# A WKV recurrence and mixture-of-LoRA layer on one core: both tiles of x turned by DMA, the norms a quarter forward, one numerator left to POOL

## The chip, the cores and the metric

The kernel runs on one core of a Trainium2 chip. The metric is the device time of one execution in microseconds. The engines are PE (TensorE), DVE (VectorE), ACT (ScalarE), POOL (GpSimd) and SP (SyncE, which issues every DMA here).

## The reference

The inputs are x and ctx, both (64, 256, 1024) in fp32, and the weights of two layers. Cut to what matters:

```python
k = layernorm(x); v = ctx                 # batch by batch: T = 256 steps in time, C = 1024 channels
# the wkv recurrence over time, for each batch and channel:
y_t = (A*p + E*v_t) / (A*q + E)           # E = exp(u + k_t - o'), A = exp(o - o'), p, q: decayed sums of the past
x1  = x + y
xn  = layernorm(x1).reshape(-1, 1024)
out = xn @ W.T                            # 1024 x 1024
probs = softmax(xn @ gate_w.T)            # 8 experts, the best 2 are kept, weights renormalised, times 16
h   = einsum('th,erh->etr', xn, A)        # rank 16 for each expert
lora = einsum('etr,eor->to', h * wmat, B)
result = x1 + out + lora
```

## The kernel before

One batch (256 rows of time, two tiles of 128, j = 0 and 1) enters in each step. 67 steps run; a step has four quarters, q = 0 to 3, and works on three batches at once: the recurrence of batch s, the residual and second norm of batch s-1, and the big product ("ffn") of batch s-2. Every engine has its own hand-written order in a function `step(s)`, and engines meet only at semaphores. `steps` writes steps -1 to 2 as straight code, steps 3 to 62 as a loop of six iterations of ten steps, and the rest as straight code. SP's program is straight code throughout.

- **First norm** (ACT, `first_norm`, L451): five passes over a tile of x leave exp(normalised x) in `e_nat`. SP moves it quadrant by quadrant with sixteen DMAs (`move_e`, L302) to `e_quad`; DVE transposes it in blocks (`turn`, L727) to `e_t`, and ctx to `v_t`, two channel groups in each quarter.
- **Recurrence**: POOL makes `ek` (e times a growth table) and `ekv` (times v). DVE makes decayed sums of both by scans (`sums`, L748): `q_ps` and, for odd quarters, `p_ps` in PSUM; for even quarters the sum of ekv goes to `past_sb` in SBUF. DVE adds the present to the denominator (`with_present`, L758), and in odd quarters to the numerator as well. In even quarters POOL makes the numerator with two instructions (L379, L391). ACT takes the reciprocal as exp(-ln) (L493, L495), POOL multiplies (`quotient`, L383) into `y_t`.
- **Residual**: PE transposes `y_t` into `yx_ps` (`turn_y`, L570), tile 0 in q=1 and tile 1 in q=2. DVE adds x (`residual`, L773). ACT normalises (`second_norm`, L466) into `xn`, tile 0 in q=2 and tile 1 in q=3.
- **xn turned and split** into a high and a low fp16 part, `x_hi` and `x_lo` in `x_parts`. Tile 0: PE transposes the fp32 tile in q=3 (`turn_x`, L583), ACT takes the high part out of PSUM (`high_x`, L510), DVE the rest (`low_x`, L781). Tile 1: ACT makes the high part (`half_x`, L483), POOL the rest (`rest_x`, L398) at the start of the next step, and SP turns both by two transposing DMAs (`turn_second`, L311).
- **Product** (PE): `project` (L592) makes hidden values and logits in `hl_ps`, tile 0 at the start of q=0, tile 1 at the start of q=2; `main` (L610) 96 products of 128x512 per step, hi*hi, hi*lo, lo*hi; `lora` the last six. DVE picks the experts from `hl_ps` (max, max_index, the copy of the two expert numbers at L809, weights), makes `hw` (L821), PE turns it (`turn_hw`, L605), ACT and DVE split it, and DVE evacuates `out_ps` onto x (`evacuate`, L766). SP stores the tile.

Of the kernel before, what the change touches and what calls it, by code (L numbers as in the profile page):

```python
# [49 lines left out]
P = 128  # L50
# [45 lines left out]
def wkv_ffn(nc, x, ctx_in, w, u, W, gate_w, A, B, out):  # L96
# [19 lines left out]
    def steps(eng, step):  # L116

        for s in range(-1, 3):
            step(Batch(None, s, NB))
        with eng.Fori(0, (NB - 4) // UNROLL) as i:  # L120
            for k in range(UNROLL):
                step(Batch(i, 3 + k, NB))
        for s in range(NB - 1, NB + 3):
            step(Batch(None, s, NB))

    with ExitStack() as stack:
# [6 lines left out]
        def sem(name):  # L133
# [22 lines left out]
        x_half = sb("x_half", [P, 2, H], F16)  # L156
# [40 lines left out]
        b_rows = sb("b_rows", [P, NE, CH * R])  # L197
# [21 lines left out]
            x_turned hi_ready lo_ready half_ready rest_ready x_moved hl_ready top_ready index_ready number_ready top_scaled e2_ready log_sum first_ready second_ready mixed  # L219
# [7 lines left out]
        MOVED = 16 * QUADS * QUADS  # L227
        stored = [S["stored0"], S["stored1"]]
# [43 lines left out]
        def _(sp):  # L272
# [38 lines left out]
            def turn_second(b):  # L311

                wait(sp, S["out_summed"], b.ago(1).count(4, 4))
                for part, ready in enumerate(("half_ready", "rest_ready")):
                    wait(sp, S[ready], b.count(1, 1))
                    sp.dma_start_transpose(x_parts[:, part, 1], x_half[:, part]).then_inc(S["x_moved"], 16)

            def step(s):
                if s.ago(-1).real:
                    load_x(s.ago(-1), 1)  # L320
                if s.ago(3).real:
                    store(s.ago(3), 1)
                if s.ago(2).real:
                    turn_second(s.ago(2))
                if s.ago(-1).real:
                    wait(sp, S["v_turned"], s.count(PAIRS, 0))
                    load_ctx(s.ago(-1))
                    move_e(s.ago(-1))
                if s.ago(2).real:
                    store(s.ago(2), 0)  # L330
                if s.loop is None and s.number == 1:
                    sp.wait_ge(S["set_split"], SETUP)
                if s.ago(-2).real:
                    load_x(s.ago(-2), 0)

# [3 lines left out]
            move_e(Batch(None, 0, NB))  # L339

# [6 lines left out]
        def _(pool):  # L347
# [12 lines left out]
            def keys(b, q):  # L360
# [22 lines left out]
            def quotient(b, q):  # L383

                if q % 2:
                    wait(pool, S["num_ready"], b.count(PAIRS, q + 1))
                else:
                    half = b.count(PAIRS // 2, q // 2 + 1)
# [9 lines left out]
            def rest_x(b):  # L398

                wait(pool, S["half_ready"], b.count(1, 1))  # L400
                nc.gpsimd.tensor_tensor(x_half[:, 1, :], xn[:, 1, :], x_half[:, 0, :], ALU.subtract).then_inc(S["rest_ready"], 1)
# [15 lines left out]
        def _(act):  # L417
# [48 lines left out]
            def second_norm(b, j):  # L466
# [3 lines left out]
                if j == 0:  # L470
                    wait(act, S["x_turned"], b.ago(1).count(2, 2))
                else:
                    wait(act, S["rest_ready"], b.ago(1).count(1, 1))
# [9 lines left out]
            def half_x(b):  # L483

                wait(act, S["xn_ready"], b.count(2, 2))
                wait(act, S["x_moved"], b.ago(1).count(32, 32))
                nc.scalar.activation(x_half[:, 0, :], xn[:, 1, :], ACT.Copy).then_inc(S["half_ready"], 1)
# [22 lines left out]
            def high_x(b, j, h):  # L510
                wait(act, S["x_turned"], b.count(2, h + 1))
                nc.scalar.activation(x_hi[:, j, HC * h:HC * h + HC, :],
                                     yx_ps[h][:, :].rearrange("p (c t) -> p c t", c=HC),
                                     ACT.Copy).then_inc(S["hi_ready"], 1)

            def step(s):
                ffn = s.ago(2)
                for q in range(4):
# [26 lines left out]
        @block.tensor  # L545
        def _(pe):
# [23 lines left out]
            def turn_y(b, j, h):  # L570
# [3 lines left out]
                if j == 0:  # L574
                    wait(pe, S["lo_ready"], b.ago(1).count(2, h + 1))
# [7 lines left out]
            def turn_x(b, j, h):  # L583

                wait(pe, S["xn_ready"], b.count(2, j + 1))
                wait(pe, S["x1_ready"], b.count(4, 2 + h + 1))
                for c in range(HC):
                    k = HC * h + c
                    mm = nc.tensor.transpose(yx_ps[h][:, c * P:c * P + P], xn[:, j, k * P:k * P + P], ident[:, :])
                mm.then_inc(S["x_turned"], 1)  # L590

            def project(b, j):  # L592

                if j == 0:
                    wait(pe, S["lo_ready"], b.count(2, 2))
                else:
                    wait(pe, S["x_moved"], b.count(32, 32))
# [30 lines left out]
            def step(s):  # L628
# [3 lines left out]
                for q in range(4):  # L632
# [24 lines left out]
        def _(dve):  # L657
# [123 lines left out]
            def low_x(b, j, h):  # L781
                at = x_lo[:, j, HC * h:HC * h + HC, :]
                wait(dve, S["hi_ready"], b.count(2, h + 1))
                nc.vector.tensor_tensor(at, yx_ps[h][:, :].rearrange("p (c t) -> p c t", c=HC),  # L784
                                        x_hi[:, j, HC * h:HC * h + HC, :], ALU.subtract).then_inc(S["lo_ready"], 1)

# [4 lines left out]
            def step(s):  # L791
                ffn = s.ago(2)
                for q in range(4):
# [46 lines left out]
                    early = s.real and not ffn.real  # L840
# [18 lines left out]
                    if s.real:  # L859
                        wait(dve, S["ekv_ready"], n)  # L860
                        if o == 0:
                            wait(dve, S["num_added"], s.count(PAIRS // 2, j))
                        sums(p_ps if o else past_sb, ekv, q, S["p_ready"], expert_numbers)
# [4 lines left out]
                    if s.real and o == 1:  # L868
# [3 lines left out]
                    if q == 1 and s.ago(1).real:  # L872
                        residual(s.ago(1), 0, 0)
                        residual(s.ago(1), 0, 1)
                    if q == 3 and s.ago(1).real:
# [37 lines left out]
```

## Time and profile before

| what | value |
|---|---|
| median of 3 runs | 2020.77 us (2020.55 to 2021.95) |
| the profiled execution | 2020.35 us, its span 2018.5 us |
| PE busy | 1896.5 us, 94% |
| DVE busy | 1897.9 us, 94% |
| ACT busy | 1634.0 us, 81% |
| POOL busy | 1426.0 us, 71% |
| DMA queue of SP | 307.39 MB, 58.7% of 16 engines |

The span runs from the first to the last instruction of the profiled execution; its own time is 1.85 us longer. Busy shares are averages over setup, loop and tail. Matmuls are pipelined and overlap, so a busy PE need not be at its peak; the distance between the starts of its instructions tells its pace.

### The profile page before, as it was taken

How to read it: one execution, taken by the hardware profiler on the slowest of the kernel's cores; microseconds unless marked ns; L12 is line 12 of the kernel's file. 1: busy time of each engine (PE TensorE's matmuls, PEld its weight loads, DVE VectorE, ACT ScalarE, POOL GpSimd, SP SyncE). 2: the span in 40 equal slices, each digit the busy share in tenths (PEclk: the TensorE clock that was granted, in tenths of full speed). 3: DMA queues.
4: the chain of work that ended last, by engine and by line, in shares of the span. 5: the costliest groups of instructions: out<-in, count | busy, mean ns of one | idle time of the engine just before them, and what ended most of it. 6: DMA issues, size and time to landing. Idle time of an engine off the chain costs nothing.

```text
span 2018.5 us, 40447 instructions
## 1 busy us (share of the span) xinstructions
PE 1896.5 (94%) x11738; PEld 1068.9 (53%) x11738; DVE 1897.9 (94%) x4280; ACT 1634.0 (81%) x3417; POOL 1426.0 (71%) x1353
## 2 busy tenths in 40 slices
PE   3199999999999999999999999999999999999999
PEld 2155555555555555555555555555555555555554
DVE  7899999999999989999999999999999999999982
ACT  5688888888888878888878888878888878888862
POOL 1677777777777767777767777767777767777760
PEclk9599999999999999999999999999999999999999
DMA  7456566556566656656656666656655655655621
GB/s 209 109 129 176 158 145 174 163 139 172 163 142 169 167 136 169 164 146 166 170 135 168 169 152 156 177 136 162 174 154 148 175 150 149 174 162 141 171 82 53
DMA packets 326201, 310.42 MB, mean 154 GB/s; under 512 B 159913, under 2 KB 292009, under 8 KB 325937
## 3 DMA queue, kind: packets, MB, share of 16 engines
q1 hardware_dynamic: 325936, 307.39, 58.7%
q8 instruction: 106, 1.74, 0.4%
q14 instruction: 159, 1.29, 0.2%
HBM read 139.50 MB, written 67.11 MB: 102 GB/s over the span
## 4 chain that ended last, share of the span: by engine, by line
DVE 63%; issue 18%; PE 11%; POOL 3%; ACT 1%; SPq 1%; DMA 1%; DVEq 0%; POOLq 0%
DVE q_ps L753 12%; DVE den L763 8%; DVE p_ps L753 7%; DVE past_sb L753 5%; DVE xb L778 5%; DVE xb L770 4%; DVE v_t L729 4%; DVE num L763 4%; DVE e_t L729 4%; POOL ek L367 3%; DVE x_parts L784 3%; PE out_ps L616 3%; PE out_ps L617 3%; PE out_ps L618 3%; DVE rt L809 2%
## 5 line engine op out<-in xcount | busy, mean ns | idle before, releaser
L616 PE MATMUL out_ps<-w_hi,x_parts 128*128 128x512 f16 x2048 | 778.6, 380 | 0.0
L617 PE MATMUL out_ps<-w_lo,x_parts 128*128 128x512 f16 x2048 | 778.2, 380 | 0.0
L618 PE MATMUL out_ps<-w_hi,x_parts 128*128 128x512 f16 x2048 | 778.1, 380 | 0.0
L367 POOL TENSOR_TENSOR ek<-e_t,grow 128x512 f32<-128x512 f32 x256 | 327.1, 1278 | 452.3 <-DVE e_t L729 452.3
L753 DVE TENSOR_TENSOR_SCAN q_ps<-own_ps,ek 128x255 f32<-128x255 f32 x512 | 325.2, 681 | 35.8 <-POOL ek L367 34.0
L375 POOL TENSOR_TENSOR ekv<-ek,v_t 128x512 f32<-128x512 f32 x256 | 326.4, 1275 | 30.6 <-DVE v_t L729 5.8
L395 POOL TENSOR_TENSOR y_t<-num,den 128x510 f32<-128x510 f32 x256 | 325.0, 1269 | 19.2 <-ACT den L495 9.4
L618 PEld LDWEIGHTS out_ps<-w_hi,x_parts 128*128 128x128 f16 x2048 | 200.8, 98 | 243.1 <-issue 2.7
L616 PEld LDWEIGHTS out_ps<-w_hi,x_parts 128*128 128x128 f16 x2048 | 204.3, 100 | 173.0 <-issue 1.9
L617 PEld LDWEIGHTS out_ps<-w_lo,x_parts 128*128 128x128 f16 x2048 | 200.9, 98 | 173.7 <-issue 1.9
L763 DVE SCALAR_TENSOR_TENSOR den<-ek,rho,q_ps 128x255 f32<-128x255 f32 x512 | 223.0, 477 | 5.0
L770 DVE SCALAR_TENSOR_TENSOR xb<-out_ps,sc,xb 128x512 f32<-128x512 f32 x256 | 182.6, 715 | 29.3 <-issue 17.8
L600 PE MATMUL hl_ps<-ag,x_parts 128*128 128x136 f16 x1024 | 188.9, 224 | 18.1 <-issue 12.2
L602 PE MATMUL hl_ps<-ag,x_parts 128*128 128x136 f16 x1024 | 189.1, 224 | 0.0
L601 PE MATMUL hl_ps<-ag,x_parts 128*128 128x136 f16 x1024 | 189.0, 224 | 0.0
L580 PE MATMUL yx_ps<-ident,y_t 128*128 128x128 f32 x1024 | 155.9, 276 | 33.1 <-POOL y_t L395 27.3
L729 DVE STREAM_TRANSPOSE e_t<-e_quad 128x512 f32<-128x512 f32 x256 | 179.5, 701 | 3.4 <-DMA e_quad<-e_nat 3.4
L729 DVE STREAM_TRANSPOSE v_t<-ctx_sb 128x512 f32<-128x512 f32 x256 | 178.2, 696 | 0.0
L580 PEld LDWEIGHTS yx_ps<-ident,y_t 128*128 128x128 f32 x1024 | 129.3, 142 | 83.1 <-POOL y_t L395 28.1
L493 ACT ACTIVATE den<-den 128x510 f32<-128x510 f32 x256 | 158.3, 619 | 17.8 <-issue 10.0
L753 DVE TENSOR_TENSOR_SCAN past_sb<-own_ps,ekv 128x255 f32<-128x255 f32 x256 | 171.7, 672 | 0.0
L778 DVE SCALAR_TENSOR_TENSOR xb<-yx_ps,xb 128x512 f32<-128x512 f32 x256 | 165.8, 683 | 4.4 <-PE yx_ps L580 4.2
(124 smaller groups left out, 3669.3 us busy)
## 6 DMA issues: line engine op xcount, KB each, us to landing
xb<-in_x_dram SPq DMA_DIRECT2D x128, 512.0 KB, 5.2
ctx_sb<-in_ctx_dram SPq DMA_DIRECT2D x256, 256.0 KB, 4.9
e_quad<-e_nat SPq DMA_DIRECT2D x1024, 64.0 KB, 2.0
out_dram<-xb SPq DMA_DIRECT2D x128, 512.0 KB, 3.3
xb<-in_L_ffn_W_dram SPq DMA_DIRECT2D x1, 2048.0 KB, 9.3
x_parts<-x_half SPq DMA_TRANSPOSE x128, 3.1
xn<-in_L_ffn_W_dram SPq DMA_DIRECT2D x1, 1024.0 KB, 11.4
x_parts<-in_L_ffn_W_dram SPq DMA_DIRECT2D x1, 1024.0 KB, 13.4
```

The source lines that it names most:

```text
L367: nc.gpsimd.tensor_tensor(ek[:, i], e_t[:, i], grow[:, 2 * q:2 * q + 2, :], ALU.mult).then_inc(S["ek_ready"], 1)
L375: nc.gpsimd.tensor_tensor(ekv[:, i], ek[:, i], v_t[:, i], ALU.mult).then_inc(S["ekv_ready"], 1)
L395: nc.gpsimd.tensor_tensor(y_t[:, b.slot(2), 2 * q:2 * q + 2, 1:T], num[:, q % 2, :, 1:T], den[:, q % 2, :, 1:T], ALU.mult).then_inc(S["y_r ...
L580: mm = nc.tensor.transpose(to, y_t[:, b.slot(2), HC * h + c, j * P:j * P + P], ident[:, :])
L616: nc.tensor.matmul(out_ps[o][:, :], x_hi[:, j, k, :], w_hi[:, k, at], start=(k == 0), stop=False)
L617: nc.tensor.matmul(out_ps[o][:, :], x_hi[:, j, k, :], w_lo[:, k, at], start=False, stop=False)
L618: nc.tensor.matmul(out_ps[o][:, :], x_lo[:, j, k, :], w_hi[:, k, at], start=False, stop=False)
L729: nc.vector.transpose(dst[:, q % 2].rearrange("p c (g i) -> p c g i", i=Q), src[:, b.slot(2), :, 2 * q * Q:2 * q * Q + 2 * Q].rearrange("p ...
L753: nc.vector.tensor_tensor_scan(out=dst[:, c, 1:T], data0=decay_ps[:, 2 * q + c:2 * q + c + 1].to_broadcast([P, T - 1]), data1=src[:, q % 2 ...
L763: nc.vector.scalar_tensor_tensor(dst[:, q % 2, c, 1:T], src[:, q % 2, c, 1:T], rho[:, 2 * q + c:2 * q + c + 1], past[:, c, 1:T], ALU.mult, ...
L770: nc.vector.scalar_tensor_tensor(at, out_ps[o][:, :], sc[:, 2:3], at, ALU.mult, ALU.add).then_inc(S["out_ready"], 1)
L778: nc.vector.scalar_tensor_tensor(at, y, 1.0, at, ALU.mult, ALU.add, accum_out=x1_sum[:, j, h:h + 1]).then_inc(S["x1_ready"], 1)
```

## The change

Tile 0 of x is turned as tile 1 was: `half_x`, `rest_x` and two transposing DMAs, each with its own half of `x_half` and its own semaphore `x_moved[j]`; PE's `turn_x`, ACT's `high_x` and DVE's `low_x` are gone. `turn_y` and `residual` move from q=1 and 2 to q=0 and 1, `second_norm` from q=2 and 3 to q=1 and 2, each with its `half_x` behind it. `first_norm` of tile 0 moves from q=0 of the step before its use to q=3 of the step before that, tile 1's to q=0. POOL makes the numerator for q=0 alone; for q=1 to 3 DVE does. The two expert numbers are written by a scalar_tensor_tensor (times 1, plus a zero from PSUM) instead of a copy. In even quarters, DVE's e_t for the next quarter stands ahead of max_index. The loop has five iterations, and the straight code behind it ten steps more. `b_rows` shares the memory of `x_half`.

```diff
-        with eng.Fori(0, (NB - 4) // UNROLL) as i:
+        with eng.Fori(0, (NB - 4) // UNROLL - 1) as i:
...
-        for s in range(NB - 1, NB + 3):
+        for s in range(NB - 1 - UNROLL, NB + 3):
...
-        x_half = sb("x_half", [P, 2, H], F16)
+        x_half = sb("x_half", [P, J, 2, H], F16)
...
+            def turn_x(b, j):
+
+                wait(sp, S["out_summed"], b.ago(1).count(4, 2 * j + 2))
                 for part, ready in enumerate(("half_ready", "rest_ready")):
-                    wait(sp, S[ready], b.count(1, 1))
-                    sp.dma_start_transpose(x_parts[:, part, 1], x_half[:, part]).then_inc(S["x_moved"], 16)
+                    wait(sp, S[ready], b.count(2, j + 1))
+                    sp.dma_start_transpose(x_parts[:, part, j], x_half[:, j, part]).then_inc(x_moved[j], 16)
...
-                if i:
-                    wait(pool, S["num_ready"], b.count(PAIRS, q - 1))
+                if q == 2:
+                    wait(pool, S["p_ready"], b.count(2 * PAIRS, 2 * (q - 1)))
                 else:
-                    wait(pool, S["p_ready"], b.count(2 * PAIRS, 2 * (q - 1)))
+                    wait(pool, S["num_ready"], b.count(SUMMED, (-2, 0, 0, 2)[q]))
...
-                if not i:
+                if q == 0:
...
                 for q in range(PAIRS):
-                    if q == 0 and s.ago(2).real:
-                        rest_x(s.ago(2))
                     last = (s, q - 1) if q else (s.ago(1), PAIRS - 1)
                     if last[0].real:
                         quotient(*last)
+                    if q == 0 and s.ago(2).real:
+                        rest_x(s.ago(2), 1)
+                    if q == 2 and s.ago(1).real:
+                        rest_x(s.ago(1), 0)
...
-                    if q in (0, 1) and s.ago(-1).real:
-                        first_norm(s.ago(-1), q)
-                    if q == 2 and s.ago(1).real:
-                        second_norm(s.ago(1), 0)
-                    if q == 3 and s.ago(1).real:
-                        high_x(s.ago(1), 0, 0)
-                        high_x(s.ago(1), 0, 1)
-                        second_norm(s.ago(1), 1)
-                        half_x(s.ago(1))
+                    if q == 0 and s.ago(-1).real:
+                        first_norm(s.ago(-1), 1)
+                    if q in (1, 2) and s.ago(1).real:
+                        second_norm(s.ago(1), q - 1)
+                        half_x(s.ago(1), q - 1)
+                    if q == 3 and s.ago(-2).real:
+                        first_norm(s.ago(-2), 0)
...
-                if j == 0:
-                    wait(pe, S["lo_ready"], b.count(2, 2))
-                else:
-                    wait(pe, S["x_moved"], b.count(32, 32))
+                wait(pe, x_moved[j], b.count(32, 32))
...
-                        if q in (1, 2) and s.ago(1).real:
-                            turn_y(s.ago(1), q - 1, h)
-                        if q == 3 and s.ago(1).real:
-                            turn_x(s.ago(1), 0, h)
+                        if q in (0, 1) and s.ago(1).real:
+                            turn_y(s.ago(1), q, h)
...
-                            nc.vector.tensor_copy(rt[:, 0:2], top_i[:, 0:2]).then_inc(S["number_ready"], 1)
+                            nc.vector.scalar_tensor_tensor(rt[:, 0:2], top_i[:, 0:2], 1.0, expert_ps[:, 0:1].to_broadcast([P, 2]),
+                                                           ALU.mult, ALU.add).then_inc(S["number_ready"], 1)
...
-                    early = s.real and not ffn.real
+                    early = s.real and (not ffn.real or o == 0)
...
-                        sums(p_ps if o else past_sb, ekv, q, S["p_ready"], expert_numbers)
+                        sums(p_ps if q else past_sb, ekv, q, S["p_ready"], expert_numbers)
...
-                    if s.real and o == 1:
+                    if s.real and q:
                         wait(dve, S["p_ready"], s.count(2 * PAIRS, 2 * (q + 1)))
                         with_present(num, ekv, p_ps, q, S["num_ready"])
```

**SP, one step of the loop.** Before, with what each row waits for (the names in brackets are semaphores; `ctx_sb` is loaded by four DMAs, `e_quad` by sixteen):

```order
L296 DMA xb<-in_x_dram 128x1024 [waits stored1,exp_ready]
L290 DMA out_dram<-xb 128x1024 [waits out_ready]
L316 DMA_TRANSPOSE x_parts<-x_half 128x8x128 [waits half_ready,out_summed]
L316 DMA_TRANSPOSE x_parts<-x_half 128x8x128 [waits rest_ready]
L300 DMA ctx_sb<-in_ctx_dram 32x8x256 [waits v_turned]
L300 DMA ctx_sb<-in_ctx_dram 32x8x256 x3
L307 DMA e_quad<-e_nat 32x2x256 [waits exp_ready]
L307 DMA e_quad<-e_nat 32x2x256 x15
L290 DMA out_dram<-xb 128x1024 [waits out_ready]
L296 DMA xb<-in_x_dram 128x1024 [waits stored0,exp_ready]
```

and with the change (line numbers are those of the changed file):

```order
L292 DMA out_dram<-xb 128x1024 [waits out_ready] x2
L298 DMA xb<-in_x_dram 128x1024 [waits stored0,exp_ready]
L302 DMA ctx_sb<-in_ctx_dram 32x8x256 [waits v_turned]
L302 DMA ctx_sb<-in_ctx_dram 32x8x256 x3
L318 DMA_TRANSPOSE x_parts<-x_half 128x8x128 [waits half_ready,out_summed]
L318 DMA_TRANSPOSE x_parts<-x_half 128x8x128 [waits rest_ready]
L298 DMA xb<-in_x_dram 128x1024 [waits stored1,exp_ready]
L309 DMA e_quad<-e_nat 32x2x256 [waits exp_ready]
L309 DMA e_quad<-e_nat 32x2x256 x15
L318 DMA_TRANSPOSE x_parts<-x_half 128x8x128 [waits half_ready,out_summed]
L318 DMA_TRANSPOSE x_parts<-x_half 128x8x128 [waits rest_ready]
```

Tile 1's transposes moved from ahead of the ctx loads to behind them, a second pair (tile 0's) stands behind the moves of e, and the loads of x are spread.

**DVE, an even quarter (q=2) from the maximum of the logits to hw.** Before:

```order
L848 MAX top<-hl_ps 128x8
L763 SCALAR_TENSOR_TENSOR den<-ek,rho,q_ps 128x255 [waits y_ready,q_ready]
L763 SCALAR_TENSOR_TENSOR den<-ek,rho,q_ps 128x255 [waits top_ready]
L858 MAX_INDEX top_i<-top,hl_ps 128x8
L753 SCALAR_TENSOR_TENSOR past_sb<-own_ps,ekv 128x255 [waits num_added]
L809 CAST rt<-top_i 128x2 [waits index_ready]
L753 SCALAR_TENSOR_TENSOR past_sb<-own_ps,ekv 128x255
L830 TENSOR_SCALAR w_second<-own_ps,rt 128x8 [waits e2_ready,number_ready]
L729 STREAM_TRANSPOSE e_t<-e_quad 128x512 [waits ek_ready]
L814 SCALAR_TENSOR_TENSOR mix<-own_ps,rt,w_second 128x8 [waits second_ready]
L729 STREAM_TRANSPOSE v_t<-ctx_sb 128x512 [waits y_first,ekv_ready]
L821 SCALAR_TENSOR_TENSOR hw<-hl_ps,rt,mix 128x128 [waits first_ready,mixed]
```

and with the change:

```order
L713 STREAM_TRANSPOSE e_t<-e_quad 128x512 [waits ek_ready]
L837 MAX_INDEX top_i<-top,hl_ps 128x8
L737 SCALAR_TENSOR_TENSOR p_ps<-own_ps,ekv 128x255 [waits ekv_ready]
L787 SCALAR_TENSOR_TENSOR rt<-top_i,own_ps 128x2 [waits index_ready]
L737 SCALAR_TENSOR_TENSOR p_ps<-own_ps,ekv 128x255
L747 SCALAR_TENSOR_TENSOR num<-ekv,rho,p_ps 128x255 [waits p_ready]
L747 SCALAR_TENSOR_TENSOR num<-ekv,rho,p_ps 128x255
L809 TENSOR_SCALAR w_second<-own_ps,rt 128x8 [waits e2_ready,number_ready]
L793 SCALAR_TENSOR_TENSOR mix<-own_ps,rt,w_second 128x8 [waits second_ready]
L713 STREAM_TRANSPOSE v_t<-ctx_sb 128x512 [waits y_first,ekv_ready]
L800 SCALAR_TENSOR_TENSOR hw<-hl_ps,rt,mix 128x128 [waits first_ready,mixed]
```

The copy became a scalar_tensor_tensor, the two numerator rows came in, and e_t moved up, ahead of max_index, so that mix now follows w_second directly.

## Rows read from the trace of the kernel before

**Rows 1.** The page: the chain of work that ended last, by engine.

```profile
DVE 63%; issue 18%; PE 11%; POOL 3%; ACT 1%; SPq 1%; DMA 1%; DVEq 0%; POOLq 0%
```

**Rows 2.** Timeline of DVE (start, length, instruction): first scans of steps 3 to 63.

```profile
132.04 1.26 DVE L753 TENSOR_TENSOR_SCAN q_ps<-own_ps,ek 128x255 f32<-128x255 f32 x2
...
881.98 1.26 DVE L753 TENSOR_TENSOR_SCAN q_ps<-own_ps,ek 128x255 f32<-128x255 f32 x2
...
911.65 1.26 DVE L753 TENSOR_TENSOR_SCAN q_ps<-own_ps,ek 128x255 f32<-128x255 f32 x2
...
1931.37 1.26 DVE L753 TENSOR_TENSOR_SCAN q_ps<-own_ps,ek 128x255 f32<-128x255 f32 x2
```

**Rows 3.** List of waits, whole span: us in total, times, longest.

```profile
DVE xb L770 <- issue: 17.8, 5, 4.2
...
DVE e_t L729 <- DMA e_quad<-e_nat: 3.4, 2, 2.2
```

**Rows 4.** Timeline of PE: projections, transposes of y, and the next matmul.

```profile
894.74 0.22 PE L600 MATMUL hl_ps<-ag,x_parts 128*128 128x136 f16 x1
...
898.75 0.60 PE L580 MATMUL yx_ps<-ident,y_t 128*128 128x128 f32 x4
899.19 0.38 PE L616 MATMUL out_ps<-w_hi,x_parts 128*128 128x512 f16 x1
...
909.67 0.22 PE L600 MATMUL hl_ps<-ag,x_parts 128*128 128x136 f16 x1
...
1959.06 0.22 PE L600 MATMUL hl_ps<-ag,x_parts 128*128 128x136 f16 x1
...
1973.12 0.22 PE L600 MATMUL hl_ps<-ag,x_parts 128*128 128x136 f16 x1
```

**Rows 5.** Timeline of DVE in one step and the start of the next.

```profile
895.06 0.71 DVE L770 SCALAR_TENSOR_TENSOR xb<-out_ps,sc,xb 128x512 f32<-128x512 f32 x1
...
899.77 0.46 DVE L809 CAST rt<-top_i 128x2 f32<-128x2 uint32 x1
...
901.54 0.18 DVE L814 SCALAR_TENSOR_TENSOR mix<-own_ps,rt,w_second 128x8 f32<-128x8 f32 x1
...
907.17 0.86 DVE L763 SCALAR_TENSOR_TENSOR num<-ekv,rho,p_ps 128x255 f32<-128x255 f32 x2
907.94 1.28 DVE L784 TENSOR_TENSOR x_parts<-yx_ps,x_parts 128x512 f16<-128x512 f32 x2
909.14 0.70 DVE L729 STREAM_TRANSPOSE e_t<-e_quad 128x512 f32<-128x512 f32 x1
909.77 0.71 DVE L770 SCALAR_TENSOR_TENSOR xb<-out_ps,sc,xb 128x512 f32<-128x512 f32 x1
...
914.47 1.32 DVE L809 CAST rt<-top_i 128x2 f32<-128x2 uint32 x1
...
918.64 1.28 DVE L753 TENSOR_TENSOR_SCAN q_ps<-own_ps,ek 128x255 f32<-128x255 f32 x2 [0.50 <-POOL ek L367]
```

**Rows 6.** Timeline of POOL: a quotient of q=1; rest_x and the quotient behind it.

```profile
898.93 1.27 POOL L395 TENSOR_TENSOR y_t<-num,den 128x510 f32<-128x510 f32 x1
...
913.63 2.13 POOL L401 TENSOR_TENSOR x_half<-xn,x_half 128x1024 f16<-128x1024 f32 x1
915.72 1.27 POOL L395 TENSOR_TENSOR y_t<-num,den 128x510 f32<-128x510 f32 x1
```

**Rows 7.** Timeline of ACT: the start of a first_norm and what follows it.

```profile
914.97 1.06 ACT L457 ACTIVATE e_nat<-xb 128x1024 f32<-128x1024 f32 x1
...
919.47 0.26 ACT L526 ACTIVATE hw_hi<-hl_ps 128x128 f16<-128x128 f32 x1
```

**Rows 8.** Timeline of SP's queue; landing of the transposes issued between 880 and 1030 us.

```profile
895.41 11.06 SPq L307 DMA_DIRECT2D e_quad<-e_nat  x16
...
912.75 4.28 SPq L316 DMA_TRANSPOSE x_parts<-x_half  x2
```
```profile
DMA to landing us min/median/max: 3.0/3.4/5.7
```

More of the change, by code:

```diff
@@ L227, in wkv_ffn @@
         MOVED = 16 * QUADS * QUADS
+        SUMMED = 2 * (PAIRS - 1)
+        x_moved = [sem(f"x_moved_tile{j}") for j in range(J)]
         stored = [S["stored0"], S["stored1"]]
@@ L334, in step @@
                     load_x(s.ago(-2), 0)
+                if s.ago(-1).real:
+                    wait(sp, S["v_turned"], s.count(PAIRS, 0))
+                    load_ctx(s.ago(-1))
+                if s.ago(2).real:
+                    turn_x(s.ago(2), 1)
+                if s.ago(-2).real:
+                    load_x(s.ago(-2), 1)
+                if s.ago(-1).real:
+                    move_e(s.ago(-1))
+                if s.ago(1).real:
+                    turn_x(s.ago(1), 0)
+                if s.ago(2).real:
+                    store(s.ago(2), 0)
             load_ctx(Batch(None, 0, NB))
@@ L383, in quotient @@
             def quotient(b, q):
-                if q % 2:
-                    wait(pool, S["num_ready"], b.count(PAIRS, q + 1))
+                if q:
+                    wait(pool, S["num_ready"], b.count(SUMMED, 2 * q))
                 else:
-                    half = b.count(PAIRS // 2, q // 2 + 1)
+                    half = b.count(1, 1)
                     wait(pool, S["share_ready"], half)
@@ L396, in quotient, with rest_x @@
                                         ALU.mult).then_inc(S["y_ready"], 1)
-            def rest_x(b):
-                wait(pool, S["half_ready"], b.count(1, 1))
-                nc.gpsimd.tensor_tensor(x_half[:, 1, :], xn[:, 1, :], x_half[:, 0, :], ALU.subtract).then_inc(S["rest_ready"], 1)
+            def rest_x(b, j):
+                wait(pool, S["half_ready"], b.count(2, j + 1))
+                nc.gpsimd.tensor_tensor(x_half[:, j, 1, :], xn[:, j, :], x_half[:, j, 0, :], ALU.subtract).then_inc(S["rest_ready"], 1)
             def step(s):
                 for q in range(PAIRS):
-                    if q == 0 and s.ago(2).real:
-                        rest_x(s.ago(2))
                     last = (s, q - 1) if q else (s.ago(1), PAIRS - 1)
@@ L469, in second_norm @@
                 wait(act, S["x1_ready"], b.count(4, 2 * j + 2))
-                if j == 0:
-                    wait(act, S["x_turned"], b.ago(1).count(2, 2))
-                else:
-                    wait(act, S["rest_ready"], b.ago(1).count(1, 1))
+                wait(act, S["rest_ready"], b.ago(1).count(2, j + 1))
                 nc.scalar.activation(junk2[:, :], x1_sum[:, j, :], ACT.Identity, scale=-1.0 / H,
@@ L481, in second_norm, with half_x @@
                                      bias=st[:, 4:5]).then_inc(S["xn_ready"], 1)
[L483 to L487, printed above, removed]
+            def half_x(b, j):
+                wait(act, S["xn_ready"], b.count(2, j + 1))
+                wait(act, x_moved[j], b.ago(1).count(32, 32))
+                nc.scalar.activation(x_half[:, j, 0, :], xn[:, j, :], ACT.Copy).then_inc(S["half_ready"], 1)
             def reciprocal(b, q):
@@ L574, in turn_y @@
                 if j == 0:
-                    wait(pe, S["lo_ready"], b.ago(1).count(2, h + 1))
+                    wait(pe, S["x1_ready"], b.ago(1).count(4, 2 + h + 1))
                 else:
@@ L860, in step @@
                         wait(dve, S["ekv_ready"], n)
-                        if o == 0:
-                            wait(dve, S["num_added"], s.count(PAIRS // 2, j))
-                        sums(p_ps if o else past_sb, ekv, q, S["p_ready"], expert_numbers)
+                        if q == 0:
+                            wait(dve, S["num_added"], s.count(1, 0))
+                        sums(p_ps if q else past_sb, ekv, q, S["p_ready"], expert_numbers)
                     else:
@@ L872, in step @@
                     if q == 1 and s.ago(1).real:
-                        residual(s.ago(1), 0, 0)
-                        residual(s.ago(1), 0, 1)
-                    if q == 3 and s.ago(1).real:
-                        low_x(s.ago(1), 0, 0)
-                        low_x(s.ago(1), 0, 1)
+                        residual(s.ago(1), 1, 0)
+                        residual(s.ago(1), 1, 1)
                     if coming[0].real and not early:
@@ L885, in step @@
                     scaled_row()
-                    if q == 2 and s.ago(1).real:
-                        residual(s.ago(1), 1, 0)
-                        residual(s.ago(1), 1, 1)
+                    if q == 0 and s.ago(1).real:
+                        residual(s.ago(1), 0, 0)
+                        residual(s.ago(1), 0, 1)
             steps(dve, step)
```

37 lines of the change are left out of this document (4 added, 33 removed).

## The prediction

> **What bounds the kernel now.** I read the chain of waits first: 63% of the path that ends last lies on DVE, 11% on PE [rows 1]. So DVE sets the pace, and the next question is by how much. One step of the loop (one batch enters each step) is the distance between two first scans of q=0 on DVE: 911.65 - 881.98 = 29.67 us [rows 2]; nearly all of the 60 steps from 132.04 to 1931.37 read alike. Those 60 steps last 1799.3 us, and 60 x 29.66 is 1779.6; the 19.7 left over are the five back edges of the loop, where the list of waits shows DVE idle on "issue", five times [rows 3]. I price a back edge at 19.7 / 5 = 3.95.
>
> PE is next. I cut a step at the first projection of a tile. From the projection of tile 1 to that of tile 0 of the next batch PE runs without a gap: 909.67 - 894.74 = 14.93. For the other half the loop always shows a wait, so I take it from the last steps, where DVE has little to do: 1973.12 - 1959.06 = 14.06 [rows 4]. PE's work per step is 28.99: DVE is the bound, by 0.7 us only. A gain on DVE alone would end there; this change also takes work from PE.
>
> **The change part by part.** I cut a DVE step at the first evacuation of a tile: half B (tile 0 to tile 1) is 909.77 - 895.06 = 14.71, half A the rest, 29.67 - 14.71 = 14.96, with 0.50 of waiting for POOL's ek in it [rows 5].
>
> 1. *Tile 0 turned by DMA, not by PE.* PE loses the two groups of four transposes of x; such a group is 899.19 - 898.75 = 0.44 [rows 4]. DVE loses low_x: 909.14 - 907.94 = 1.20 [rows 5]. ACT swaps two conversions of 128x512 for one of 128x1024, as many elements. POOL gains one rest_x, 915.72 - 913.63 = 2.09 [rows 6]. SP gains two transposes.
>
> 2. *Numerator of q=2 made by DVE.* DVE gains one pair, 0.86 [rows 5]; its scans now go to PSUM, as those of q=1 and 3 do. POOL loses a multiplication by rho and an addition, each about as long as its quotient row of 1.27 or a little less [rows 6], so with rest_x it comes out even.
>
> 3. *The two expert numbers as scalar_tensor_tensor instead of a CAST.* The two CASTs of a step take 0.46 and 1.32 [rows 5]. The long one starts 0.84 after POOL's rest_x of 913.63 and ends when that ends [rows 6]; the same happens in other steps, so it waits for POOL. The new form has its second input in PSUM, as the mix row has, and the mix row takes 0.18 beside a busy POOL [rows 5]. Bounds: 0.18, or no gain at all if the new form still waits. I take 0.18, the row of the same operation: 0.28 and 1.14 saved. Against that, the mix row now stands right behind the weight it needs, about 0.1 in each half (estimate from the 0.2 length of such small rows).
>
> 4. *y turned, summed and normalised a quarter earlier.* Both residual pairs now lie in half A; a pair is as long as the low_x pair, 1.20, since both are 128x512 out of PSUM.
>
> DVE: half B 14.71 - 1.20 - 1.20 - 0.28 + 0.86 + 0.1 = 13.0; half A 14.96 - 0.50 - 1.14 + 1.20 + 0.1 = 14.6. PE: half B loses two groups of y and two of x, 14.93 - 1.76 = 13.17; half A gains two of y, 14.06 + 0.88 = 14.94. So PE is the longer one in both halves, by 0.2 and 0.3, and **the step becomes PE's 28.1**. The margins are thin and each crossing (hw to PE, logits to DVE) can cost a few hundredths: I take **28.2**.
>
> *What must arrive in time* (clock from the first scan of q=0). DVE starts the last evacuations 911.65 - 909.77 = 1.9 before the next first scan [rows 2, 5], and PE its projection of tile 0 about 0.4 after them: at 26.7, and that of tile 1 13.2 earlier, at 13.5.
>
> POOL: in half A it does ek, ekv, quotient, rest_x, ek in a row. Today the ek of q=1 could start at 917.0 (915.72 plus 1.27) and be done at 918.3 [rows 6], 9.16 after the e_t of 909.14; DVE needs 9.0 - 1.14 + 1.20 + 0.1 = 9.16 for that way [rows 5]. A tie: a wait of 0.2 there is still covered by half A's margin.
>
> ACT and SP: a first_norm takes 919.47 - 914.97 = 4.50 and starts 914.97 - 911.65 = 3.3 into the step [rows 2, 7]. Tile 0's now runs in q=3 of the step before, so tile 1's ends at 7.8 at the latest, where today the moves of e wait for it until 895.41 - 881.98 = 13.4. These sixteen take 11.06 [rows 8], to 18.9. Then SP issues tile 0's transposes. Their low part needs rest_x, which follows the quotient of q=1; that ends 18.2 into the step today [rows 6] and about 1 earlier then, so rest_x ends at 19.3; behind the high part the low part goes out at 20.2. Landings took 3.0 to 5.7 [rows 8]: tile 0 is there between 23.2 and 25.9, 0.8 before PE needs it at the worst. Behind this wait SP holds only a store. Tile 1: rest_x ends near 5.5, and behind it on SP stand one load and the moves of e, which can't start before 7; it lands between 8.5 and 11.2 and is needed at 13.5. SP is busy for at most 4.28 more per step [rows 8], beside 28.2.
>
> The Trainium skill, "VectorE: DVE Perf Modes" (The three transpose paths, Rules for kernel authors), speaks against this: a 128x128 two-byte tile costs 390 ns on TensorE and 1309 ns by DMA, and TensorE is to be used where PSUM will do. One after the other, the 16 tiles of a pair would be 20.9 us (estimate from that page), tile 0 would land near 41, and the step would be some 14 us longer. The rows stand against it: a transpose of eight such tiles landed after 3.4 at the median [rows 8]. How far landings may stretch is the slower rival below.
>
> 5. *One iteration of ten steps moved from the loop to the straight code.* Four back edges instead of five: -3.95. Straight code shows no such wait today; if it stalled as a back edge does, nothing would be gained.
>
> **Sum.** Before: 132.0 to step 3, 1799.3, and 2018.5 - 1931.4 = 87.1 of tail. After: the start loses 2 x 1.20 of low_x and 1.42 of CAST, gains two numerators of 0.86, and should lose about 2 of the 3.4 that DVE waits there for e_quad [rows 3], as those moves go out earlier: 128. Steps 60 x 28.2 = 1692. Back edges 4 x 3.95 = 15.8. Tail 86 (two PE-paced groups of x less). Together 1921.8, and 1.85 for what lies around the span (2020.35 - 2018.5): **1924 us**. The profiled execution lies 0.4 under the median of the runs.
>
> **Rivals.**
> - *A tie is lost* (POOL's row of ek to ek in half A, or hw reaching PE late in half B). For it: margins of 0.2 to 0.3 against rests of 9. Against it: ACT and PE give slack elsewhere. Step 28.6 to 29.2: 1948 to 1984. Chance 0.12.
> - *The new number row still waits for POOL.* Half A 15.76 against PE's 14.94: step 28.9, plus 0.1 from half B, 29.0: 1972. Against it: no DVE row with a PSUM input shows that wait. Chance 0.04.
> - *Transposes land late: slower.* The place is SP's queue, the price one to one: if tile 0's low part lands later than 26.7 - 20.2 = 6.5 after its issue, PE waits at the projection with nothing to do. The sum without steps is 229.8, so the time is that of before at a step of 29.8, a landing of 8.2; at 11 the step is 32.6 and the time 2188. For it: more small packets, and tile 1's pair behind 2 MB of store, x and ctx (two tiles of 128x1024 and a batch of ctx, in fp32). Against it: the longest landing in ten was 5.7. The skill's "DMA: Bandwidth & Descriptors" (Queues, rings and completion order) has descriptors of one queue consumed in ring order, which would make tile 1's pair wait for those 2 MB; no run here shows that order yet. Chance 0.05.
> - *The start and the back edges give more* (the first steps at their own pace, 2.5 an edge): 1905 to 1910. Chance 0.04.
>
> **How the numbers follow.** The forecast holds steps of 28.1 to 28.6, that is 1918 to 1948, and from 1910 with an earlier start: chance 0.75. The range 1907 to 1955 takes in the unknown start (4 us either way), the edges, and the near end of the lost tie: some 0.82. Changes under 0.2%, about 4 us, can't be told from none. Faster 0.95, same 0.01 (a landing of just 8), slower 0.04.
>
> **What would show it.** Right: DVE's first scans about 28.2 apart; PE with no gap but at four back edges; DVE waiting for out_ps ahead of the first evacuation of each tile; number rows of 0.2 whatever POOL does; transposes of tile 0 issued near 19 and 20 after the first scan. Wrong: PE waiting at the first projection for x_parts (late landing), DVE's q_ps scans waiting for ek by more than 0.3 (lost tie), or long number rows. If steps are 28.2 and the total is off by over 10, the start or the edges were mis-sized.

## The result, and the profile after

| | before | changed |
|---|---|---|
| median of the runs | 2020.66 us (4 runs) | 1938.87 us (4 runs, 1935.95 to 1939.45) |
| ratio | | 0.9592, 95% interval 0.9575 to 0.9608 |
| the profiled execution | 2020.35 us, span 2018.5 us | 1939.45 us, span 1937.6 us |

The forecast was 1924 us in a range of 1907 to 1955. The change is 4.1% faster; the forecast was 15 us too low. Since the changed profile shows where those 15 us are, I go through it in the order of the forecast.

The page of the changed kernel: busy times, DMA queue, chain, and two rows of the DMA issues (last number: us to landing).

```profile
PE 1834.1 (95%) x11226; PEld 1008.8 (52%) x11226; DVE 1812.2 (94%) x4280; ACT 1625.1 (84%) x3353; POOL 1412.0 (73%) x1289
...
q1 hardware_dynamic: 461104, 340.96, 74.3%
...
PE 73%; SPq 12%; DMA 7%; DVE 4%; issue 2%; ACT 0%; DVEq 0%; POOL 0%
...
ctx_sb<-in_ctx_dram SPq DMA_DIRECT2D x256, 256.0 KB, 6.8
...
x_parts<-x_half SPq DMA_TRANSPOSE x256, 3.5
```

The chain that was 63% DVE [rows 1] is now 73% PE and 4% DVE: the bound moved as forecast. But SP's queue and DMA, one per cent each before, make up 19%, and that is not in the forecast's sum. Timeline of PE in the changed kernel, the first projection of each tile (start, length):

```profile
131.63 0.22 PE L586 MATMUL hl_ps<-ag,x_parts 128*128 128x136 f16 x1
...
273.31 0.22 PE L586 MATMUL hl_ps<-ag,x_parts 128*128 128x136 f16 x1
...
288.24 0.22 PE L586 MATMUL hl_ps<-ag,x_parts 128*128 128x136 f16 x1
...
301.49 0.22 PE L586 MATMUL hl_ps<-ag,x_parts 128*128 128x136 f16 x1
...
691.79 0.23 PE L586 MATMUL hl_ps<-ag,x_parts 128*128 128x136 f16 x1 [1.05 <-DMA x_parts<-x_half]
...
1850.88 0.22 PE L586 MATMUL hl_ps<-ag,x_parts 128*128 128x136 f16 x1
```

An undisturbed step is 301.49 - 273.31 = 28.18, in halves of 14.93 and 13.25 (forecast: 14.94 and 13.17, step taken as 28.2). In the second half PE waits 0.07 for hw: in run 5 below it is 13.18. The 60 steps from 131.63 to 1850.88 last 1719.25, and 60 x 28.18 is 1690.8. By the distances between projections, the other 28.4 are made up of these: 14.4 lie at the four back edges (3.6 each; forecast 3.95), and 14.0 in steps where x_parts came late, as at 691.79 (some 11 for tile 1 in 16 steps, some 3 for tile 0 in 7).

The list of waits, changed kernel (us in total, times, longest), and the transposing DMAs' own view:

```profile
DVE xb L754 <- PE out_ps L611: 38.6, 76, 3.9
...
PE hl_ps L586 <- DMA x_parts<-x_half: 24.1, 19, 13.5
...
DVE q_ps L737 <- POOL ek L373: 2.6, 7, 1.1
```
```profile
L318 SPq DMA_TRANSPOSE x_parts<-x_half x256: 1232/1356/4707, 94.3 to 1910.1; - x128
...
DMA to landing us min/median/max: 3.0/3.5/10.7
```

DVE now waits for PE's last product ahead of its evacuation, as forecast. PE waits for x_parts 24.1 us: 13.5 of them once, at the very first projection, the rest in the loop. In the first line of the second fence 1232/1356/4707 are the shortest, median and longest time in ns that SP takes to issue one transpose: 1.2 us at the least and 4.7 at the most. Landings reach 10.7 us, against 5.7 in the stretch I had read before [rows 8]. One late step, SP and POOL of the changed kernel:

```profile
680.56 7.26 SPq L318 DMA_TRANSPOSE x_parts<-x_half  x2
687.91 0.53 SPq L298 DMA_DIRECT2D xb<-in_x_dram  x1
688.48 10.93 SPq L309 DMA_DIRECT2D e_quad<-e_nat  x16
699.51 2.63 SPq L318 DMA_TRANSPOSE x_parts<-x_half  x2
```
```profile
680.30 2.14 POOL L407 TENSOR_TENSOR x_half<-xn,x_half 128x1024 f16<-128x1024 f32 x1
```

The low part is ready at 680.30 + 2.14 = 682.44, yet SP is done with tile 1's pair only at 687.82; tile 0's pair, behind the moves of e and not behind loads from HBM, takes 2.63. PE wanted the tile at 675.65 + 14.93 = 690.58 and began at 691.79. The other steps are close to this: counted from the first scan of q=0, the low part of tile 1 landed after 10.5 to 14.9 us in the 60 steps, 12.8 at the median, and PE wants it at 14.93 - 1.48 = 13.45 (the scan starts 1.48 behind the projection of tile 0).

The sum against the forecast's terms (DVE's first scan of step 3 is at 133.11, that of step 63 at 1852.36):

| term | forecast | measured | difference |
|---|---|---|---|
| start, to the first scan of step 3 | 128 | 133.1 | +5.1 |
| 60 steps (60 x 28.18) | 1692 | 1690.8 | -1.2 |
| late transposes | not in the sum | 14.0 | +14.0 |
| four back edges | 15.8 | 14.4 | -1.4 |
| tail | 86 | 85.2 | -0.8 |
| span | 1921.8 | 1937.6 | +15.7 |

### The profile page after: what moved, and what is told of

Its sections match the earlier page's. It is cut to its first block, busy times and chain, and to the rows that moved or that the text cites. A ratio compares the mean times of both kernels' runs of the same rounds, so it can differ in the third digit from the quotient of the medians.

```text
span 1937.6 us, 39140 instructions
## 1 busy us (share of the span) xinstructions
PE 1834.1 (95%) x11226; PEld 1008.8 (52%) x11226; DVE 1812.2 (94%) x4280; ACT 1625.1 (84%) x3353; POOL 1412.0 (73%) x1289
## 2 busy tenths in 40 slices
DMA packets 461352, 343.79 MB, mean 177 GB/s; under 512 B 295080, under 2 KB 427176, under 8 KB 461104
## 3 DMA queue, kind: packets, MB, share of 16 engines
q1 hardware_dynamic: 461104, 340.96, 74.3%
## 4 chain that ended last, share of the span: by engine, by line
PE 73%; SPq 12%; DMA 7%; DVE 4%; issue 2%; ACT 0%; DVEq 0%; POOL 0%
PE out_ps L602 18%; PE out_ps L603 18%; PE out_ps L604 18%; DMA x_parts<-x_half 6%; SPq L318 5%; PE yx_ps L578 4%; SPq L309 4%; PE hl_ps L586 3%; PE hl_ps L588 3%; PE hl_ps L587 2%; SPq L302 2%; PE out_ps L611 2%; PE out_ps L609 2%; PE out_ps L610 2%; DMA x_half<-in_L_ffn_B_dram 1%
## 5 line engine op out<-in xcount | busy, mean ns | idle before, releaser
L407 POOL TENSOR_TENSOR x_half<-xn,x_half 128x1024 f16<-128x1024 f32 x128 | 273.6, 2137 | 18.5 <-ACT x_half L492 18.5
L737 DVE TENSOR_TENSOR_SCAN p_ps<-own_ps,ekv 128x255 f32<-128x255 f32 x384 | 246.7, 680 | 0.0
L754 DVE SCALAR_TENSOR_TENSOR xb<-out_ps,sc,xb 128x512 f32<-128x512 f32 x256 | 186.8, 731 | 52.0 <-PE out_ps L611 38.6
L586 PE MATMUL hl_ps<-ag,x_parts 128*128 128x136 f16 x1024 | 189.3, 224 | 35.0 <-DMA x_parts<-x_half 24.1
```

Of the source, the lines that this page charges most:

```text
L407: nc.gpsimd.tensor_tensor(x_half[:, j, 1, :], xn[:, j, :], x_half[:, j, 0, :], ALU.subtract).then_inc(S["rest_ready"], 1)
L586: nc.tensor.matmul(hl_ps[:, 0:AG], x_hi[:, j, k, :], ag_hi[:, k, :], start=(k == 0), stop=False)
L737: nc.vector.tensor_tensor_scan(out=dst[:, c, 1:T], data0=decay_ps[:, 2 * q + c:2 * q + c + 1].to_broadcast([P, T - 1]), data1=src[:, q % 2 ...
```

## The experiments

My theory after this: the bound is PE's 28.18, and the 14 us above it come from **the order of SP's queue**: tile 1's pair stands behind the loads of ctx and waits for their bytes (T1). The rival is **DMA load as a whole**: 74.3% of 16 engines instead of 58.7%, whatever the order (T2). Other runs test single terms of the sum. The kernel before took 2019.5, 2017.9 and 2018.6 us beside the three groups of runs.

### 1. Tile 1's transposes ahead of ctx

```diff
+                if s.ago(2).real:
+                    turn_x(s.ago(2), 1)
                 if s.ago(-1).real:
                     wait(sp, S["v_turned"], s.count(PAIRS, 0))
                     load_ctx(s.ago(-1))
-                if s.ago(2).real:
-                    turn_x(s.ago(2), 1)
```

> The changed kernel with one exchange on SP: the transposes of tile 1 go out ahead of the loads of ctx instead of behind them. Theory T1 (the pair is held up in the queue by the 1 MB of ctx ahead of it): issue of the pair falls from 6 to 8 us to under 4.5 us, tile 1's 11 us of late arrivals at PE go: 1925 to 1930 us. T2 (the landings stretch because the DMA engines are 74% busy, whatever the order): 1935 to 1941 us. T3 (ctx then delays the moves of e, and tile 0's pair behind them comes late): above 1945 us.

Measured: 1917.67 us (5 runs, 1916.35 to 1920.71), ratio to before 0.9502, interval 0.9489 to 0.9515: 21 us under the changed kernel. Waits and transposing DMAs of this kernel:

```profile
PE hl_ps L586 <- DMA x_parts<-x_half: 13.6, 1, 13.6
```
```profile
L318 SPq DMA_TRANSPOSE x_parts<-x_half x256: 1232/1271/2727, 91.7 to 1887.7; - x128
...
DMA to landing us min/median/max: 3.0/3.2/7.9
```

The wait for x_parts is there once, at the start, and the 60 steps take 1699.9 us, 9.1 over 60 x 28.18, 8.8 of it at the four edges. The low part of tile 1 now lands 8.4 us after the first scan at the median instead of 12.8. The same bytes move in less time, with the DMA engines busier (77.3% of 16), so T2 is out, and T3 too. I expected 1925 to 1930 and it is 7 below that: besides the 14.0 of late transposes, 5.6 went at the edges (late transposes had made them longer as well), and the start was 3.0 earlier, which belongs to the execution (run 7).

### 2. An eighth of ctx, order as changed

```diff
             def load_ctx(b):
+                few = slice(0, T // Q if b.number < 2 else 1)
                 for a in range(QUADS):
-                    sp.dma_start(ctx_sb[a * Q:a * Q + Q, b.slot(2)], ctx_v[b.index, a]).then_inc(ctx_loaded[b.slot(2)], 16)
+                    sp.dma_start(ctx_sb[a * Q:a * Q + Q, b.slot(2), few], ctx_v[b.index, a][:, few]).then_inc(ctx_loaded[b.slot(2)], 16)
```

> The changed kernel in its own order, but from the third batch on each of the four loads of ctx moves an eighth of its bytes (the rest of a batch's ctx is then that of an earlier batch; everything else is computed). Theory T1 (the bytes of ctx ahead of tile 1's transposes in the queue hold them up): the late transposes of the changed kernel go although the order is as it was: 1915 to 1926 us. Rival (the place on SP itself, its instructions and semaphore waits, holds the pair up): 1934 to 1941 us.

Measured: 1917.87 us (0.9506, 0.9492 to 0.9521). This kernel leaves out 7/8 of ctx from the third batch on, so its result is another one. With the changed kernel's order, its instructions and its waits on SP, the late steps are gone, and the low part of tile 1 lands 8.4 us after the first scan at the median: what held the pair up was the bytes of ctx ahead of it (and their packets, which go with them), not its place on SP. By itself this run also lowers the load of the DMA engines:

```profile
q1 hardware_dynamic: 405552, 284.07, 58.6%
```

so it would fit T2 too; run 1, with all the bytes, excludes that.

The Trainium skill, "DMA: Bandwidth & Descriptors" (Queues, rings and completion order), says that each DMA engine consumes the descriptors of a queue in ring order. Both runs agree with it: the pair takes 7.3 us to issue behind ctx in the step shown above, and with ctx behind it or cut to an eighth no issue of one transpose takes more than 2.7 us.

### 3. The expert numbers alone, in the kernel before

```diff
-    nc.vector.tensor_copy(rt[:, 0:2], top_i[:, 0:2]).then_inc(S["number_ready"], 1)
+    nc.vector.scalar_tensor_tensor(rt[:, 0:2], top_i[:, 0:2], 1.0, expert_ps[:, 0:1].to_broadcast([P, 2]),
+                                   ALU.mult, ALU.add).then_inc(S["number_ready"], 1)
```

> The kernel before, with one edit: the two expert numbers by a scalar_tensor_tensor whose second input is a zero from PSUM, instead of the copy. Theory (the copy waits for POOL, the new form does not): number rows of about 0.2 us, DVE 1.4 us shorter per step, and PE's 28.99 becomes the bound, so 60 x 0.67 = 40 us less: 1975 to 1985 us. Rival (the new row also waits for POOL, or another row of DVE waits in its place): 2012 to 2022 us, number rows of 1 us and more.

Measured: 1982.35 us (0.9817, 0.9802 to 0.9832), in the middle of the theory's range. The number rows by shape, of this kernel:

```profile
L809 DVE SCALAR_TENSOR_TENSOR rt<-top_i,own_ps 128x2 f32<-128x2 uint32 x128 | 16.9, 132 | 0.1
```

132 ns instead of a mean of 835 for the copies, and PE's halves are 14.06 and 14.93 without a gap: the 28.99 of [rows 4]. One line of the change, made alone in the kernel before, is worth 37 us; the whole change is worth 82.

### 4. The copy put back into the changed kernel

The edit of run 3 reversed.

> The changed kernel with the copy of the expert numbers put back. Theory: DVE's half A becomes 14.6 + 1.14 = 15.7 against PE's 14.94 and half B 13.3 against PE's 13.25, a step of 29.0: 60 x 0.85 = 51 us more, less up to 14 us of late transposes that DVE's time then hides: 1977 to 1991 us, copies of about 1.3 us in one half. Rival (the margin of DVE hides it): 1936 to 1945 us.

Measured: 2042.35 us (1.0114, 1.0099 to 1.013): 103 us above the changed kernel and slower than the kernel before, twice what I expected. The 60 steps took 1821.6 us against 1719.25, 1.7 us more each, late transposes and edges included. DVE and POOL of this kernel:

```profile
910.86 0.94 DVE L787 CAST rt<-top_i 128x2 f32<-128x2 uint32 x1
...
924.91 1.91 DVE L787 CAST rt<-top_i 128x2 f32<-128x2 uint32 x1
```
```profile
909.64 2.13 POOL L407 TENSOR_TENSOR x_half<-xn,x_half 128x1024 f16<-128x1024 f32 x1
...
924.65 2.15 POOL L407 TENSOR_TENSOR x_half<-xn,x_half 128x1024 f16<-128x1024 f32 x1
```

Both copies end with POOL's rest_x: 911.80 against 911.77, 926.82 against 926.80. Of the 128 copies of this kernel 119 end within 0.03 us of the end of a POOL row; the other 9 take 0.14 to 0.17. I had priced the copy by the kernel before, where one of the two met rest_x (0.46 and 1.32, [rows 5]). The short one waited as well, for a quotient: 899.77 + 0.46 = 900.23, and the quotient ended at 898.93 + 1.27 = 900.20 [rows 6]. The change adds a rest_x to the other half, so both can meet one, here 0.94 and 1.91. The new form costs 0.12 and 0.15 at the same place, so it saves 2.58 in this step and 2.24 on average (2 x 1.255 less 2 x 0.136), not 1.42, and without it the change would have lost.

The Trainium skill, "SBUF — State Buffer" (Who interferes with whom), has a copy able to take both of VectorE's port pairs, one of them shared with GpSimd, and the later of the two then blocked until the other is done. These ends agree with that; no run here shows the ports themselves.

### 5. The numerator of q=2 back on POOL

```diff
-                if q == 0:
+                if not i:
                     wait(pool, S["ekv_ready"], n)
...
-                    if s.real and q:
+                    if s.real and o == 1:
                         wait(dve, S["p_ready"], s.count(2 * PAIRS, 2 * (q + 1)))
                         with_present(num, ekv, p_ps, q, S["num_ready"])
```

(with the semaphore counts and the scans' destination of the kernel before)

> The changed kernel with the numerator of q=2 put back on POOL (as that of q=0). DVE gets 0.86 us back in half B, where PE is the bound, so nothing is gained in any case. Theory A (POOL has room for 2.4 us more per step): 1934 to 1945 us. Theory B (with rest_x of tile 0 in the same quarter the keys of POOL come late and DVE waits for ek or ekv, 0.5 to 2 us a step): 1965 to 2060 us, and waits of DVE for POOL in the list.

Measured: 1939.59 us (0.9602, 0.9581 to 0.9622), the changed kernel's time. POOL has room. DVE waits for its ek for 67.0 us in all, in 65 places, instead of 2.6, but PE is the bound and the time stays. Moving this numerator bought nothing by itself.

### 6. Tile 0 turned by PE again

On top of run 1: `turn_x` as two groups of transposes on PE in q=2, `high_x` and `low_x` in q=3, no `rest_x` and no DMA for tile 0.

```diff
+                        if q == 2 and s.ago(1).real:
+                            turn_x(s.ago(1), 0, h)
...
+                    if q == 3 and s.ago(1).real:
+                        low_x(s.ago(1), 0, 0)
+                        low_x(s.ago(1), 0, 1)
```

> The kernel with the transposes of tile 1 ahead of ctx, where tile 0 of x is turned by PE, ACT and DVE as in the kernel before (two groups on PE in q=2, high_x and low_x in q=3, no rest_x and no transposing DMAs for tile 0). Theory: PE gets 0.88 us per step back, DVE 1.2, all of it in the half where DVE's margin is 0.2: a step of 29.1 to 29.5, so 55 to 80 us more than 1917.7: 1970 to 1998 us. Rival (the transposes on PE and the split on DVE hide in what the others leave): 1916 to 1930 us.

Measured: 1967.46 us (0.9746, 0.9731 to 0.9761), 49.8 above run 1. Timeline of PE in this kernel:

```profile
889.35 0.22 PE L607 MATMUL hl_ps<-ag,x_parts 128*128 128x136 f16 x1
...
904.28 0.22 PE L607 MATMUL hl_ps<-ag,x_parts 128*128 128x136 f16 x1
...
918.34 0.22 PE L607 MATMUL hl_ps<-ag,x_parts 128*128 128x136 f16 x1
```

The halves are 14.93 and 14.06, a step of 28.99, and PE has no idle time from 880 to 1000: it is all PE's, and DVE's extra 1.2 hides. A step is 0.81 longer, and 60 x 0.81 = 48.6. I had expected 0.9 to 1.3, since I took 0.88 for the two groups and saw no room left on DVE.

### 7. No loop, and a PE that does not stand idle

On top of run 1, all steps as straight code:

```diff
-        with eng.Fori(0, (NB - 4) // UNROLL - 1) as i:
-            for k in range(UNROLL):
-                step(Batch(i, 3 + k, NB))
-        for s in range(NB - 1 - UNROLL, NB + 3):
+        for s in range(3, NB + 3):
```

> The kernel with the transposes of tile 1 ahead of ctx, and no loop: all 67 steps as straight code. Theory (four back edges cost the 9 us over 60 x 28.18 that the trace of that kernel has at them, and straight code has no stall of its own): 1906 to 1911 us. Rival (straight code stalls for its instructions as a back edge does): 1916 to 1930 us.

Measured: **1910.63 us** (5 runs, 1910.06 to 1911.2), ratio 0.9465, interval 0.9452 to 0.9478: the fastest kernel here. First projections of steps 3 and 63:

```profile
131.02 0.22 PE L583 MATMUL hl_ps<-ag,x_parts 128*128 128x136 f16 x1
...
1822.31 0.22 PE L583 MATMUL hl_ps<-ag,x_parts 128*128 128x136 f16 x1
```

60 steps in 1691.29 us, 28.19 each: straight code has no stall, and nothing but PE's work and its 0.07 of waiting for hw is left in them. Four edges cost 8.6 by the traces (7.0 by the medians), 2.2 each once no transpose is late. The first projection of all came at 99.99 here, at 97.72 in run 1 and at 100.68 in the changed kernel's profile, and these three kernels do the same up to there: 3 us of the start belong to the execution (the first moves of e were issued at 18.80 in run 1 and at 20.89 in that profile, behind the initial loads).

The first half step on PE took 17.5 to 17.8 us instead of 14.93 in these kernels, the granted clock 0.50 after 13.6 us of standing idle, the lower of its two levels (1.2 GHz). Two more kernels fill that wait with matmuls on the weights, whose result nothing reads, 40 (below) and 60 of them:

```diff
                 if s.loop is None and s.number == 2:
                     pe.wait_ge(S["set_split"], SETUP)
+                    for _ in range(40):
+                        nc.tensor.matmul(out_ps[0][:, :], w_hi[:, 0, 0:P], w_hi[:, 0, 0:HALF], start=True, stop=True)
```

> As the straight kernel, and PE does 40 matmuls of 128x512 on the weights, whose result nothing reads, in the 13.6 us in which it waits for the first transposed x. Theory (the first 5 us of PE's first product run at a granted clock of 0.5 because PE was idle before): the first half step falls from 17.6 to 14.9 us and the time by 2.7 us against the straight kernel. Rival (the granted clock stays low, or the matmuls themselves delay the projection): 0 to 3 us more than the straight kernel.

> As the run with 40 matmuls on the weights, with 60 of them. There the 40 took 8.9 us, PE then stood idle for 4.8 us, and the granted clock was back at 0.5 in the first 3 us of the product: the half step took 16.7 us. Theory (what the clock wants is that PE does not stand idle just before): 60 fill the 13.6 us, the first half step takes 14.9 to 15.2 us and the time is 2 to 3 us under the straight kernel's 1910.6: 1907.5 to 1909. Rival (the low clock comes with the first product itself): half step of 16.5 us and more, 1910 us and more.

Measured: 1910.16 us with 40 (0.9463, 0.945 to 0.9476), 1909.98 with 60 (0.9459, 0.9446 to 0.9472): no gain that can be told from none. With 40, PE stood idle for 4.8 us ahead of the projection and the clock was low again (0.56 over the 3 us from 100). With 60 it stayed up. Windows of that kernel around the first projection at 100.42 (columns: length, busy time of PE, PEld, DVE, ACT, POOL, then PE's granted clock, DMA share, GB/s), and the first projections:

```profile
97.00:100.00 3.00, 3.00 (x15) 1.16 (x12) 1.88 (x4) 2.94 (x6) 2.92 (x5) 1.00 0.63 101
100.00:103.00 3.00, 2.62 (x31) 2.00 (x31) 2.96 (x7) 2.87 (x6) 2.50 (x3) 1.00 0.91 219
```
```profile
100.42 0.23 PE L583 MATMUL hl_ps<-ag,x_parts 128*128 128x136 f16 x1 [0.38 <-DMA x_parts<-x_half]
...
117.10 0.22 PE L583 MATMUL hl_ps<-ag,x_parts 128*128 128x136 f16 x1
```

So neither brings the gain expected: with 40 the clock was low again, and with 60 it is at its upper level (2.4 GHz), yet the half is 16.68 in both. The rival of the run with 60 has the right numbers for a wrong reason, as the low clock did not come with the first product. With 60, PE now waits 1.52 us for POOL's y_t in that half and 0.41 for hw in the next, which is 13.81 instead of 13.25. Both halves together are 30.5 with 60 and with 40, against 31.0. The slow clock lay beside POOL and DVE in the first steps and cost some 0.5 us at the most.

## Why the prediction was right, and where it missed

That the time lies in the range is in part luck: the room above 1924 was left for the start, the edges and the near end of a lost tie, and it was late transposes, which the sum did not have, that took it (14.0 of the 15.7 us).

- **The bound moves from DVE to PE, step 28.2:** right, 28.18. DVE's work came out at 1661.9 us of busy time in the 60 steps, 27.7 a step, where the forecast had 13.0 + 14.6 = 27.6. Run 3 shows the first half of it by itself (PE's 28.99 as bound), run 6 the second (28.99 to 28.18 by taking tile 0 off PE).
- **The number rows:** the direction was right and the price too low. The sum took 1.42 per step; run 4 shows 2.24 on average and 2.58 where the copy meets rest_x in both halves, as the change itself brings a second rest_x under it. It didn't matter for the time only because PE is the bound. The rival that the new row still waits for POOL is out (all 128 rows take 0.12 to 0.16).
- **The ties:** held. DVE waited for POOL's ek 2.6 us in all, and hw cost PE 0.07 per step, within the hundredths that the forecast had added to PE's 28.1.
- **"Transposes land in time":** the step that failed. The forecast had tile 1's pair landing 8.5 to 11.2 into the step, from landings of 3.0 to 5.7 that were read where the pair stood ahead of ctx; the order rows showed that it moves behind them. Measured is 10.5 to 14.9, where PE wants it at 13.45. The ring order stood among the rivals as a reason for a late tile 1, and I gave it no price in the sum. Its price is 14.0 us here in late steps, and it makes the edges longer too: runs 1 and 2. Tile 0, on which the slower rival rested, was hardly late (some 3 us in all), but closer than forecast: as SP was held by tile 1's pair, the moves of e began 11.0 into the step at the median instead of 7.8, and tile 0's transposes went out at 21.9 and 23.2, not near 19 and 20, which was one of the signs of being right. With an eighth of ctx (run 2) the moves begin at 7.25 and the low part goes out at 19.7, where the forecast had 7.8 and 20.2.
- **The start:** 128 against 133.1; this term missed too. The forecast took 4 us off the 132.0 of before, from DVE's rows in the first steps. From the first scan of step 0 to that of step 3 the change gained more, 83.9 us against 90.6. What the sum left out lies ahead of that scan: ACT's first_norm of tile 0, moved a quarter forward, now runs among ACT's conversions of the weights (from 39.01 to 43.59), and DVE waits for one of these. Timeline of DVE in the changed kernel:

```profile
44.19 1.41 DVE L709 SCALAR_TENSOR_TENSOR w_lo<-out_ps,sc,w_hi 128x512 f16<-128x512 f32 x2 [3.08 <-ACT w_hi L444]
```

The first scan of step 0 then starts at 49.25; before, it came at 41.49. Of the 7.8 between them, 3.4 stand ahead of the row in which DVE takes the largest values of the weights together (28.97 against 25.61; it is at 25.93 in run 1, so nearly all of this is the execution's). The other 4.4 stand behind that row, in run 1 too. That first_norm is their cause is read from this trace and not tested: no run has it at its old place. The slow clock behind the first projection is nearly covered (the run with 60 matmuls).

- **Back edges:** 3.6 instead of 3.95; 2.2 of it is the edge, and the rest came with the late transposes (run 1).
- **Transposes by DMA instead of PE:** right. Eight tiles landed after 3.5 us at the median, and run 6 has the DMA gaining 0.81 us a step, since PE is the bound. By the price per tile of the Trainium skill, "VectorE: DVE Perf Modes" (The three transpose paths), the forecast's estimate for 16 tiles one after the other made the step some 14 us longer; the measured 28.18 does not agree with that.

Left open: most of the late steps of tile 1 came at every fifth batch from 8 to 58 (43 and 53 by 0.1 and 0.3 us only), besides 10, 20 and 40 just ahead of a back edge, and xb has five slots; which transfer is slower in those was not tried.

## What to carry to other kernels

When a transfer that an engine will soon wait for is moved in a queue, count the bytes that now stand ahead of it, and put it ahead of loads that have time: one exchange of two calls was worth another 21 us here. A landing time read from a trace holds for the place in the queue at which it was read. And a small row that waits for another engine is to be priced at its new neighbours, not at its old ones.

## What the runs showed of the hardware

- A VectorE copy of 128x2 (uint32 to fp32) took 0.14 to 0.17 us where it did not wait and up to 1.92 beside a GpSimd row, and then ended within 0.03 us of that row's end (124 of 128 copies in the kernel before, 119 in run 4). The same values by a scalar_tensor_tensor with one input in PSUM took 0.12 to 0.16.
- A pair of transposes of 128x1024 in fp16 takes some 3 to 4 us of all 16 DMA engines, in 2112 packets ((461104 - 325936) / 64). This is an estimate from shares of busy time, and depends on what else the engines carry: (0.743 x 1937.6 - 0.587 x 2018.5) / 64 = 4.0 from the changed kernel and the one before, (0.773 x 1915.3 - 0.658 x 1966.1) / 64 = 2.9 from runs 1 and 6, which differ in tile 0's transposes alone on SP.
- SP is held while issuing: up to 4.7 us for one transpose behind ctx, 1.2 at the least.
- A half step of PE at a low granted clock can be worth almost nothing: it was 2.7 us longer, and the clock kept up by 60 matmuls gained 0.5 us, as much as 40 with which it fell again (0.56).
